# A cross-attention kernel: another order of its start, and the values' copy moved in its loop

## The chip, the cores and the metric

The kernel runs on one NeuronCore of a Trainium2 chip. A core has TensorE (PE: matrix products into PSUM, its accumulator memory of eight banks), VectorE (DVE), ScalarE (ACT), GpSimd (POOL) and SyncE (SP, which here only issues DMAs), and each works through a program of its own; they meet at semaphores. The metric is the device time of one execution in microseconds (us), the median of several.

## The reference

One layer over x (512 tokens of 512 features) and a context of 8192 tokens of 384 features. Cross-attention over the context comes first, and all that this text speaks of is in it; a self-attention with ALiBi bias and a routed feed-forward layer of 8 experts follow. All in float32:

```python
q = (layernorm(x) @ Wq + bq)            # 16 heads of 32
k = (ctx @ Wk + bk)                     # 8192 keys
v = (ctx @ Wv + bv)
attn = softmax(clip(q @ k.T * 32**-0.5, -1e4, 1e4))
x = x + (attn @ v) @ Wo + bo
x = x + self_attention(layernorm(x));  x = x + routed_ffn(layernorm(x))
```

## The kernel before

`cross_attention` works through the context in 16 blocks `b` of 512 keys. A block has 4 groups `g`, each of 4 heads (128 rows of features), and a group 4 units `c` of 128 keys. One unit is: two pairs of score matmuls (`scores`, L322), their exponentials on ACT (`exps`, L427, two heads each), the sum of the exponentials into `den_acc` on DVE (L549), and later the product with the values (`weighted`, L329, four narrow matmuls side by side). No maximum is subtracted; a test behind the loop sends rare cases down another path.

Accuracy comes from splitting float32 numbers into a high and a low float32r half. The context halves are made by ACT (`ctx_high`, L431) and POOL (`ctx_low`, L185), the weights' halves at the start by ACT (L437, L439) and DVE (L511, L514). A projection of keys (L303) or values (L300) is then 9 matmuls (3 slices by high·high, high·low, low·high). Keys and queries are copied by DMA so that both halves stand above each other in 128 partitions: `k_stack` (8 DMAs a group, from `stack`) and the queries' stack in `wide` (`stack_q`), so that one matmul does both halves.

The order inside a group is written out by hand. PE's list of a group in the loop: eight slots `q` of scores (two matmuls each), and between them the 9 value matmuls and 9 key matmuls of the group two further on, cut by the tuples `v_cuts` and `k_cuts`; then the 16 `weighted` matmuls of the group before. The values' and keys' products share PSUM bank 7: the keys' first matmul waits until ACT has copied the values out (`v_kept`, `keep_v`, L406 in even and L408 in odd blocks), and the next values' first one until DVE has taken the keys' low half (`kl_kept`, `keep_kl`, L495). ACT's list of a group: eight exponentials, behind the fourth the copy `keep_v`, behind the eighth the keys' high half `keep_kh` (L416). DVE's: four sums, and between them `keep_o` (L507, out of bank 6) and `keep_kl`. The scores go round the six banks 0 to 5, so that slot `q` waits for the exponential of slot `q - 3`. SP issues the stacks and the loads of the context.

Before the first group stand: the loads; the first two groups' values and keys; the layer norm of x (`vector_moments` L64, `scalar_roots` L72, `vector_normalise` L79), its transposes (L87) and their copies (L95, L100); the queries' projection (L361, 16 full float32 matmuls, each of two passes); for each of 4 groups of queries three DVE operations (L527, L530, L532); and the queries' stack, groups 0 and 1 from SP, 2 and 3 from POOL.

## Time and profile before

| | us |
|---|---|
| median of three runs | 1201.88 (1199.6 to 1202.46) |
| profiled execution, its time | 1199.75 |
| its span, first to last instruction | 1198.1 |
| busy: PE, DVE, ACT, POOL | 1110.0, 956.0, 802.2, 241.0 |
| granted clock of TensorE, mean of the span | 0.971 |

The profile is of one execution. A row of the timeline gives the start in us from the span's start, the time from the first start to the last end of the merged instructions, the engine, the line, the operation, what it writes and reads, how many, and in brackets how long the engine was idle ahead of it and what ended that. Matmuls overlap: a row of six lasts less than six rows of one. PEld is the weight load ahead of a matmul. A granted clock of 1.00 is 2.4 GHz, of 0.5 it is 1.2 GHz.

### The profile page before, as it was taken

The page shows a single profiled execution, that of the slowest core. Times are in us where ns is not written, and L with a number is a line of the kernel's source. Part 1 is how long each engine was busy: PE and PEld are TensorE (multiplying, and loading weights), DVE is VectorE, ACT ScalarE, POOL GpSimd, SP SyncE. Part 2 cuts the span into 40 slices and gives each one's busy share as a digit, 9 for nine tenths or more (in the row PEclk, how much of TensorE's full clock was granted, in tenths as well). Part 3 has the DMA queues.
Part 4 walks back from the last instruction along what each step waited for, and adds up shares of the span by engine and source line. Part 5 has one row for each costly group of instructions (what it writes and reads, how often), then busy time and mean ns, then how long its engine had stood idle before and what let it go on. Part 6 is the DMA issues. An engine that isn't in the chain of part 4 may idle for free. (4 is left out here: it accounts for less than half of the span.)

```text
span 1198.1 us, 17376 instructions
## 1 busy us (share of the span) xinstructions
PE 1110.0 (93%) x6005; PEld 726.1 (61%) x6005; DVE 956.0 (80%) x701; ACT 802.2 (67%) x923; POOL 241.0 (20%) x189
## 2 busy tenths in 40 slices
PE   5699999999999999999999999987799649999997
PEld 3365656565656565656565666632575548888885
DVE  3388888989888889888898888896514568888886
ACT  4277777777768687777686877662446227777775
POOL 2101201102012011020120120002630114544454
PEclk9799999999999999999999999999799869999999
DMA  7852534343535444434344343316580369999991
GB/s 228 188 138 73 129 100 104 100 106 96 131 71 130 101 100 105 116 88 120 84 117 114 87 119 84 98 44 222 104 178 18 141 262 382 363 370 339 360 358 61
DMA packets 73018, 183.58 MB, mean 153 GB/s; under 512 B 13868, under 2 KB 14892, under 8 KB 64191
## 3 DMA queue, kind: packets, MB, share of 16 engines
q1 hardware_dynamic: 68400, 170.16, 47.9%
q0 software_dynamic: 4576, 12.91, 4.2%
q8 instruction: 22, 0.36, 0.1%
q14 instruction: 20, 0.16, 0.0%
HBM read 101.07 MB, written 5.41 MB: 89 GB/s over the span
## 5 line engine op out<-in xcount | busy, mean ns | idle before, releaser
L549 DVE TENSOR_TENSOR den_acc<-den_acc,probs 128x2048 f32<-128x2048 f32 x220 | 511.1, 2323 | 87.7 <-ACT probs L427 80.3
L427 ACT ACTIVATE probs<-psum 128x1024 f32<-128x1024 f32 x448 | 428.4, 1051 | 208.3 <-PE psum L322 205.4
L322 PE MATMUL psum<-wide,k_stack 128*128 128x512 f32 x1024 | 296.4, 401 | 12.4 <-issue 10.6
L322 PEld LDWEIGHTS psum<-wide,k_stack 128*128 128x128 f32 x1024 | 187.5, 189 | 106.6 <-issue 63.4
L185 POOL TENSOR_TENSOR ctx_l<-ctx_raw,ctx_h 128x512 fp32r<-128x512 f32 x48 | 94.1, 1976 | 606.1 <-ACT ctx_h L431 606.1
L329 PE MATMUL psum<-probs,v 128*32 128x512 f32 x1792 | 207.0, 599 | 4.0 <-DVE o_acc L507 4.0
L1704 DVE TENSOR_TENSOR wsplit_l<-w,wsplit_h 128x2048 fp32r<-128x2048 f32 x68 | 154.1, 2285 | 4.2 <-ACT wsplit_h L1700 3.8
L1700 ACT CAST wsplit_h<-w 128x2048 fp32r<-128x2048 f32 x68 | 129.7, 1910 | 15.7 <-PE psum L2036 15.7
L329 PEld LDWEIGHTS psum<-probs,v 128*32 128x32 f32 x1792 | 51.8, 110 | 123.4 <-issue 118.1
L300 PE MATMUL psum<-wv_h,ctx_h 128*128 128x512 f32 x192 | 76.3, 397 | 12.8 <-DVE wv_l L511 12.1
L303 PE MATMUL psum<-ctx_h,wk_h 128*128 128x512 f32 x192 | 81.6, 425 | 4.7 <-ACT v L406 1.9
L549 DVE TENSOR_TENSOR den_acc<-den_acc,x 128x2048 f32<-128x2048 f32 x32 | 79.6, 2489 | 0.1
L300 PE MATMUL psum<-wv_l,ctx_h 128*128 128x512 f32 x192 | 75.8, 395 | 0.0
L300 PE MATMUL psum<-wv_h,ctx_l 128*128 128x512 f32 x192 | 75.5, 393 | 0.0
L303 PE MATMUL psum<-ctx_h,wk_l 128*128 128x512 f32 x192 | 75.3, 392 | 0.0
L303 PE MATMUL psum<-ctx_l,wk_h 128*128 128x512 f32 x192 | 74.8, 389 | 0.0
L427 ACT ACTIVATE x<-psum 128x1024 f32<-128x1024 f32 x64 | 64.5, 1065 | 0.0
L303 PEld LDWEIGHTS psum<-ctx_h,wk_h 128*128 128x128 f32 x192 | 35.9, 187 | 36.3 <-ACT v L408 15.9
L2036 PE MATMUL psum<-wsplit_h,xg_l 128*128 128x512 f32 x132 | 51.8, 393 | 0.0
L2036 PE MATMUL psum<-wsplit_l,xg_h 128*128 128x512 f32 x132 | 51.7, 392 | 0.0
L2036 PE MATMUL psum<-wsplit_h,hT_h 128*128 128x512 f32 x128 | 51.6, 403 | 0.0
L2036 PE MATMUL psum<-wsplit_h,xg_h 128*128 128x512 f32 x132 | 51.5, 390 | 0.0
(243 smaller groups left out, 1429.7 us busy)
## 6 DMA issues: line engine op xcount, KB each, us to landing
w<-in_w SPq DMA_DIRECT2D x68, 1024.0 KB, 7.1
k_stack<-k_split SPq DMA_DIRECT2D x504, 128.0 KB, 2.7
ctx_raw<-in_ctxT SPq DMA_DIRECT2D x16, 768.0 KB, 4.8
q_stack_s<-qh_s SPq DMA_DIRECT2D x8, 256.0 KB, 5.8
k_stack_s<-khl_s POOLq DMA_DIRECT2D x8, 256.0 KB, 7.2
x_in<-in_x SPq DMA_DIRECT2D x1, 1024.0 KB, 10.4
wq<-in_Wq SPq DMA_DIRECT2D x1, 1024.0 KB, 11.0
k_stack<-k_split_second SPq DMA_DIRECT2D x8, 128.0 KB, 2.7
```

What stands on the lines that cost most here:

```text
L185: pool.tensor_tensor(cl[par][:, k, :], craw[par][:, k, :], ch[par][:, k, :].bitcast(F32), ALU.subtract).then_inc(cl_done, 1)
L300: last = pe.matmul(v_bank(b * G + g), c[:, k, cols], w[:, k, :], start=(m == 0), stop=(m == 8))
L303: last = pe.matmul(bank(ps, 7), w[:, k, cols], c[:, k, :], start=(m == 0), stop=(m == 8))
L322: last = pe.matmul(sbank(2 * (q % SP) + j), ks[:, g % 2, 2 * pair + j, c * P:c * P + P], qs[:, 2 * pair + j, g, :], start=True, stop=True)
L329: last = pe.matmul(ps[D * j:D * j + D, 6 * 512:7 * 512], v_place(par, c, g)[:, D * j:D * j + D], pr[(g * CB + c) % RING][:, j, :], start=( ...
L427: act.activation(pr[i % RING][:, 2 * pair:2 * pair + 2, :], ps[:, at * 1024:at * 1024 + 1024], ACT.Exp).then_inc((ea_done, eb_done)[pair], 1)
L549: dve.tensor_tensor(dacc[:, g, :, :], dacc[:, g, :, :], pr[i % RING][:, :, :], ALU.add).then_inc(den_added, 1)
L1700: act.copy(wh[i % HC][:, :, :], raw[i][:, :, :]).then_inc(wh_done, 1)
L1704: dve.tensor_tensor(wl[i % HC][:, :, :], raw[i][:, :, :], wh[i % HC][:, :, :].bitcast(F32), ALU.subtract).then_inc(wl_done, 1)
L2036: mm = pe.matmul(out, x[a][:, xcols, :], w[b], start=False, stop=(last and m == 2))
```

## The change

At the start, x and the identity are loaded first and the values' weights last; 34 small matmuls on a tile of ones (`WARM`) run ahead of the transposes; the queries' projection comes first, with the first group's keys behind its first quarter and the second group's behind its last; the values of groups 0, 1 and 2 and the keys of group 2 move into the first group's slots (`first_products`). All queries' stacks are issued by POOL (groups 0, 1 and then 2 with 3), the keys' stacks by SP. ACT's tables for the square root and the exponential are loaded by two tiny activations ahead of their use, and POOL's context halves wait for the layer norm.

In the loop, the value matmuls stand behind slots 1 and 2 in place of 2 and 3, the key matmuls behind slots 4 to 7, and ACT's copy of the values stands behind the third exponential of a group in place of the fourth. At the end the last group's weighted sum goes to bank 7 and so no longer waits for `keep_o` of the group before.

```diff
+WARM = 34
...
-qh, ql = [[at(f"{n}{i}", [P, 2, T], place + j * size // 2, F32R) for i, place in enumerate((pr_at, oacc_at))]
+qh, ql = [[at(f"{n}{i}", [P, 2, T], place + j * size // 2, F32R) for i, place in enumerate((pr_at + 4 * size, oacc_at))]
...
-        return bank(ps, 6 if isinstance(m, int) and m < 2 else 7)
+        return bank(ps, 6 if isinstance(m, int) and m in (0, 2) else 7)
...
+    def stack_q(eng, g, n, done):
+        eng.wait_ge(q_split, g + n)
...
+        sp.dma_start(x, d["x"].rearrange("(t p) c -> p t c", p=P)).then_inc(x_in, 16)
+        sp.dma_start(s.ident[:, :], d["ident"]).then_inc(ident_in, 16)
         sp.dma_start(craw[0], ctxT[:, :, 0:KB]).then_inc(ctx0_in, 16)
+        sp.dma_start(wk_raw, d["Wk"].rearrange(rows, p=P)).then_inc(wk_in, 16)
+        sp.dma_start(wq, d["Wq"].rearrange(rows, p=P)).then_inc(wq_in_q_out, 16)
+        sp.dma_start(s.cols[:, :], d["cols"]).then_inc(small_in, 16)
         sp.dma_start(wv_raw, d["Wv"].rearrange(rows, p=P)).then_inc(wv_in, 16)
-        sp.dma_start(wk_raw, d["Wk"].rearrange(rows, p=P)).then_inc(wk_in, 16)
-        sp.dma_start(x, d["x"].rearrange("(t p) c -> p t c", p=P)).then_inc(x_in, 16)
-        sp.dma_start(s.ident[:, :], d["ident"]).then_inc(small_in, 16)
-        sp.dma_start(s.cols[:, :], d["cols"]).then_inc(small_in, 16)
-        sp.dma_start(wq, d["Wq"].rearrange(rows, p=P)).then_inc(wq_in_q_out, 16)
         sp.dma_start(craw[1], ctxT[:, :, KB:2 * KB]).then_inc(ctx_loaded, 16)
-        stack(0, 0)
-        stack(0, 1)
-        stack_q(sp, 0, (0, 1), q_stacked_first)
+        stack(sp, 0, 0)
...
         pool.memset(s.eps[:, :], EPS).then_inc(consts, 1)
-        pool.memset(s.ones[:, :], 1.0)
+        pool.memset(s.ones[:, :], 1.0).then_inc(consts, 1)
+        pool.wait_ge(s.ln.xn_done, NT)
         for k in range(NK):
             ctx_low(pool, 0, 0, k)
+        stack_q(pool, 0, 1, q_stacked_first)
+        stack_q(pool, 1, 1, q_stacked_second)
+        stack_q(pool, 2, 2, q_stacked_pool)
         for k in range(NK):
             ctx_low(pool, 1, 1, k)
-        stack_q(pool, 2, (0, 1), q_stacked_pool)
...
+                if isinstance(m, int) and m < 3:
+                    done, n = {"v0": (None, 0), "v1": (kl_kept, 2), "v2": (v_kept, 1),
+                               "k0": (None, 0), "k1": (kl_kept, 1), "k2": (v_kept, 2)}[f"{kind}{m}"]
+                    if n:
+                        pe.wait_ge(done, n)
...
-                pe.wait_ge(v_kept, 2)
+                pe.wait_ge(v_kept, 3)
...
-        pe.wait_ge(w_low, 1)
-        product(0, 0, "v", 0, 0, 9)
-        pe.wait_ge(w_low, 2)
-        product(0, 0, "k", 0, 0, 9)
-        product(0, 0, "v", 1, 0, 9)
-        product(0, 0, "k", 1, 0, 9)
-        pe.wait_ge(small_in, 32)
+        pe.wait_ge(consts, 2)
+        for _ in range(WARM):
+            pe.matmul(bank(ps, 5, P), s.ones[:, :], s.ones[:, :], start=True, stop=True)
+        pe.wait_ge(ident_in, 16)
         s.ln.tensor_turn(pe, 0, xn)
         pe.wait_ge(wq_in_q_out, 16)
         s.ln.wait_kept(pe, 0)
         for g in range(G):
...
                 last = pe.matmul(bank(ps, g), wq[:, k, g * P:g * P + P], xnT[:, k, :],
                                  start=(k == 0), stop=(k == NC - 1))
             last.then_inc(q_done, 1)
-        pe.wait_ge(q_copied, 2 * G - 1)
+            if g == 0:
+                pe.wait_ge(cl_done, NK)
+                pe.wait_ge(w_low, 1)
+                product(0, 0, "k", 0, 0, 9)
+        product(0, 0, "k", 1, 0, 9)
+        pe.wait_ge(q_copied, 3)
         pe.wait_ge(q_stacked_first, 16 * 2 * HG)
+        def first_products(q):
+            for kind, g, lo, hi in ((), (("v", 0, 0, 5),), (("v", 0, 5, 9),), (("v", 1, 0, 5),),
+                                    (("v", 1, 5, 9),), (("v", 2, 0, 4),), (("v", 2, 4, 9),),
+                                    (("k", 2, 0, 9),))[q]:
+                if kind == "v" and g + lo == 0:
+                    pe.wait_ge(w_low, 2)
+                product(0, 0, kind, g, lo, hi)
...
+                    if first and par == 0 and g == 1:
+                        pe.wait_ge(q_stacked_second, 2 * 16 * HG)
...
-                    v_cuts = (0, 0, 0, 5, 9, 9, 9, 9, 9)
-                    k_cuts = (0, 0, 0, 0, 0, 0, 3, 6, 9)
+                    v_cuts = (0, 0, 4, 9, 9, 9, 9, 9, 9)
+                    k_cuts = (0, 0, 0, 0, 0, 3, 5, 7, 9)
                     for q in range(2 * CB):
+                        if first and par == 0 and g == 0 and q == 1:
+                            pe.wait_ge(q_copied, 2 * G - 1)
                         scores(b, g, q // 2, q % 2)
+                        if first and par == 0 and g == 0:
+                            first_products(q)
+                            continue
...
-        pe.wait_ge(o_kept, NB * G - 1)
+        pe.wait_ge(kl_kept, NB * G)
         for c in range(CB):
             pe.wait_ge(eb_done, NB * U - CB + c + 1)
-            weighted(1, G - 1, c)
+            weighted(1, G - 1, c, 7)
...
+        act.wait_ge(consts, 1)
+        act.activation(early[:, 0:1], s.eps[:, :], ACT.Sqrt)
+        s.ln.scalar_roots(act, 0)
         act.wait_ge(ctx0_in, 16)
         for k in range(NK):
             ctx_high(0, k)
+        act.wait_ge(wk_in, 16)
+        act.copy(wk[0][:, :, :], wk_raw).then_inc(w_high, 1)
+        s.ln.scalar_keep(act, 0, xnT)
         act.wait_ge(wv_in, 16)
         act.copy(wv[0][:, :, :], wv_raw).then_inc(w_high, 1)
-        act.wait_ge(wk_in, 16)
-        act.copy(wk[0][:, :, :], wk_raw).then_inc(w_high, 1)
-        act.wait_ge(consts, 1)
-        s.ln.scalar_roots(act, 0)
-        act.wait_ge(small_in, 32)
-        keep_v(0, 0, 0)
+        act.activation(early[:, 1:2], s.eps[:, :], ACT.Exp)
+        act.wait_ge(small_in, 16)
         keep_kh(0, 0)
-        keep_v(0, 0, 1)
-        keep_kh(0, 1)
-        s.ln.scalar_keep(act, 0, xnT)
         act.wait_ge(ctx_loaded, 16)
         for k in range(NK):
             ctx_high(1, k)
+        keep_kh(0, 1)
...
-                    exps(b, i, 1)
-                    if c == 1:
+                    if first and par == 0 and g == 0:
+                        if c > 0:
+                            keep_v(0, 0, c - 1)
+                    elif c == 1:
                         if g < 2:
                             keep_v(b, par, g + 2)
                         elif not end:
                             keep_v(b + 1, 1 - par, g - 2)
+                    exps(b, i, 1)
...
-        dve.wait_ge(w_high, 1)
-        dve.tensor_tensor(wv[1][:, :, :], wv_raw, wv[0][:, :, :].bitcast(F32), ALU.subtract)\
-           .then_inc(w_low, 1)
-        dve.wait_ge(w_high, 2)
-        dve.tensor_tensor(wk[1][:, :, :], wk_raw, wk[0][:, :, :].bitcast(F32), ALU.subtract)\
-           .then_inc(w_low, 1)
         dve.wait_ge(x_in, 16)
         s.ln.vector_moments(dve, 0, x)
         s.ln.vector_normalise(dve, 0, x, xn)
-        keep_kl(0, 0)
-        keep_kl(0, 1)
+        dve.wait_ge(w_high, 1)
+        dve.tensor_tensor(wk[1][:, :, :], wk_raw, wk[0][:, :, :].bitcast(F32), ALU.subtract)\
+           .then_inc(w_low, 1)
         s.ln.vector_keep(dve, 0, xnT)
+        dve.wait_ge(small_in, 16)
         for g in range(G):
...
             dve.wait_ge(q_copied, 2 * g + 2)
             dve.tensor_tensor(ql[g // 2][:, g % 2, :], qf[:, g, :], qh[g // 2][:, g % 2, :].bitcast(F32),
                               ALU.subtract).then_inc(q_split, 1)
+            if g == 0:
+                keep_kl(0, 0)
+        keep_kl(0, 1)
+        dve.wait_ge(w_high, 2)
+        dve.tensor_tensor(wv[1][:, :, :], wv_raw, wv[0][:, :, :].bitcast(F32), ALU.subtract)\
+           .then_inc(w_low, 1)
...
-        keep_o(NB - 1, G - 1)
+        keep_o(NB - 1, G - 1, 7)
```

Three places as the programs have them. PE, inside a group of the loop, from the second part of the value product to the first key matmul (L300/L307 values, L303/L310 keys, L322/L329 scores). Before:

```order
L322 MATMUL psum<-wide,k_stack 128x512 [waits ea_done]
L322 MATMUL psum<-wide,k_stack 128x512
L300 MATMUL psum<-wv_h,ctx_l 128x512
L300 MATMUL psum<-wv_h,ctx_h 128x512
L300 MATMUL psum<-wv_l,ctx_h 128x512
L300 MATMUL psum<-wv_h,ctx_l 128x512
L322 MATMUL psum<-wide,k_stack 128x512 [waits eb_done]
L322 MATMUL psum<-wide,k_stack 128x512
L322 MATMUL psum<-wide,k_stack 128x512 [waits ea_done]
L322 MATMUL psum<-wide,k_stack 128x512
L303 MATMUL psum<-ctx_h,wk_h 128x512 [waits v_kept]
```

And after:

```order
L329 MATMUL psum<-wide,k_stack 128x512 x2
L307 MATMUL psum<-wv_l,ctx_h 128x512
L307 MATMUL psum<-wv_h,ctx_l 128x512
L307 MATMUL psum<-wv_h,ctx_h 128x512
L307 MATMUL psum<-wv_l,ctx_h 128x512
L307 MATMUL psum<-wv_h,ctx_l 128x512
L329 MATMUL psum<-wide,k_stack 128x512 [waits ea_done]
L329 MATMUL psum<-wide,k_stack 128x512
L329 MATMUL psum<-wide,k_stack 128x512 [waits eb_done]
L329 MATMUL psum<-wide,k_stack 128x512
L310 MATMUL psum<-ctx_h,wk_h 128x512 [waits v_kept]
```

The value product ends behind slot 2 in place of slot 3; four score matmuls stand between it and the first key matmul, as before.

ACT, in the same group: the exponentials (L427/L452, named by the `probs` buffer they write) and the copy of the values (L408/L433). Before:

```order
L427 ACTIVATE probs1<-psum 128x1024 [waits den_added,pv_done,sa_ready]
L427 ACTIVATE probs1<-psum 128x1024 [waits sb_ready]
L408 COPY v<-psum 128x4x128 [waits pv_done,v_made]
L427 ACTIVATE probs2<-psum 128x1024 [waits den_added,pv_done,sa_ready]
L427 ACTIVATE probs2<-psum 128x1024 [waits sb_ready]
```

And after:

```order
L452 ACTIVATE probs1<-psum 128x1024 [waits den_added,pv_done,sa_ready]
L433 COPY v<-psum 128x4x128 [waits pv_done,v_made]
L452 ACTIVATE probs1<-psum 128x1024 [waits sb_ready]
L452 ACTIVATE probs2<-psum 128x1024 [waits den_added,pv_done,sa_ready]
L452 ACTIVATE probs2<-psum 128x1024 [waits sb_ready]
```

The copy has moved one exponential ahead.

DVE, at the start, from the layer norm's last step to the first group of queries. Before:

```order
L79 TENSOR_SCALAR xn_54<-x_in,ln_mv,ln_rstd 128x512 [waits ln_rstd_done]
L79 TENSOR_SCALAR xn_54<-x_in,ln_mv,ln_rstd 128x512 x3
L495 SCALAR_TENSOR_TENSOR k_split<-psum,cols,k_split 128x512 [waits kh_kept]
L495 SCALAR_TENSOR_TENSOR k_split_second<-psum,cols,k_split_second 128x512 [waits kh_kept]
L95 COPY xnT_56<-psum 128x512 [waits ln_turned] x2
L527 TENSOR_SCALAR x<-psum,cols 128x512 [waits q_done]
L530 CAST qh_62<-x 128x512 [waits q_copied]
L532 TENSOR_TENSOR ql_64<-x,qh_62 128x512 [waits q_copied]
```

And after:

```order
L80 TENSOR_SCALAR xn_54<-x_in,ln_mv,ln_rstd 128x512 [waits ln_rstd_done]
L80 TENSOR_SCALAR xn_54<-x_in,ln_mv,ln_rstd 128x512 x3
L541 TENSOR_TENSOR wk_l<-wk_raw,wk_h 128x1536 [waits w_high]
L96 COPY xnT_56<-psum 128x512 [waits ln_turned] x2
L549 TENSOR_SCALAR x<-psum,cols 128x512 [waits q_done,small_in]
L552 CAST qh_62<-x 128x512 [waits q_copied]
L554 TENSOR_TENSOR ql_64<-x,qh_62 128x512 [waits q_copied]
L522 SCALAR_TENSOR_TENSOR k_split<-psum,cols,k_split 128x512 [waits kh_kept]
```

The low half of the keys' weights now stands between the layer norm and the copies of its transposes, and the first keys' low half behind the first queries; the values' weights' low half (L560) comes last before the sums.

## Rows read from the trace of the kernel before

**Rows 1.** Busy time by stretch: start, loop up to group 62, its last groups, the rest.

```profile
0.00:50.68 50.68, 26.36 (x84) 15.51 (x85) 19.05 (x31) 13.71 (x18) 12.29 (x21) 0.92 0.74 204
50.68:73.45 22.77, 22.59 (x100) 15.28 (x100) 16.61 (x10) 17.26 (x20) 0.00 (x0) 0.87 0.60 150
73.45:786.04 712.59, 707.87 (x3965) 429.87 (x3961) 626.57 (x361) 532.95 (x642) 86.63 (x42) 1.00 0.42 104
786.04:816.06 30.02, 23.11 (x132) 8.23 (x128) 21.91 (x13) 14.88 (x16) 0.00 (x0) 0.94 0.15 36
816.06:1198.10 382.04, 330.08 (x1733) 257.18 (x1733) 271.91 (x288) 223.39 (x227) 142.13 (x126) 0.93 0.72 248
```

**Rows 2.** Timeline of PE, one group of the loop and the next one's start.

```profile
418.02 1.65 PE L322 MATMUL psum<-wide,k_stack 128*128 128x512 f32 x6
419.51 0.39 PE L300 MATMUL psum<-wv_h,ctx_h 128*128 128x512 f32 x1
...
423.10 0.50 PE L303 MATMUL psum<-ctx_h,wk_h 128*128 128x512 f32 x1
423.44 0.40 PE L303 MATMUL psum<-ctx_h,wk_l 128*128 128x512 f32 x1
...
429.84 0.50 PE L322 MATMUL psum<-wide,k_stack 128*128 128x512 f32 x1
```

**Rows 3.** Timeline of ACT and DVE in the same group.

```profile
418.79 3.78 ACT L427 ACTIVATE probs<-psum 128x1024 f32<-128x1024 f32 x4 [2.80 <-PE psum L322]
420.76 2.29 DVE L549 TENSOR_TENSOR den_acc<-den_acc,probs 128x2048 f32<-128x2048 f32 x1 [1.05 <-ACT probs L427]
422.43 0.62 ACT L406 COPY v<-psum 128x512 f32<-128x512 f32 x1
...
428.83 2.71 DVE L549 TENSOR_TENSOR den_acc<-den_acc,x 128x2048 f32<-128x2048 f32 x1
```

**Rows 4.** Waits in the loop, 73.45 to 786: total, times, longest.

```profile
PEld psum L303 <- ACT v L408: 15.9, 32, 0.6
PEld psum L303 <- ACT v L406: 14.1, 28, 0.6
```

**Rows 5.** Timeline of the start, ACT, DVE and PE.

```profile
6.07 1.66 ACT L431 CAST ctx_h<-ctx_raw 128x512 fp32r<-128x512 f32 x3 [3.87 <-DMA ctx_raw<-in_ctxT]
...
10.11 1.47 ACT L439 CAST wk_h<-wk_raw 128x1536 fp32r<-128x1536 f32 x1 [0.55 <-DMA wk_raw<-in_Wk]
12.02 1.75 DVE L514 TENSOR_TENSOR wk_l<-wk_raw,wk_h 128x1536 fp32r<-128x1536 f32 x1
...
13.68 2.46 DVE L64 BATCH_NORM_STATS2 ln_stats<-x_in 128x6 f32<-128x512 f32 x4
...
16.50 1.28 ACT L72 ACT_TABLE_LOAD   x1 [4.92 <-DVE ln_mv L67]
...
18.34 1.92 DVE L79 TENSOR_SCALAR xn<-x_in,ln_mv,ln_rstd 128x512 f32<-128x512 f32 x4
...
24.77 1.29 DVE L95 COPY xnT<-psum 128x512 f32<-128x512 f32 x2
...
26.16 13.97 PE L361 MATMUL psum<-xnT,wq 128*128 128x512 f32 x32 [1.10 <-DVE xnT L95]
...
50.71 2.90 PE L322 MATMUL psum<-wide,k_stack 128*128 128x512 f32 x6 [10.58 <-issue]
```

**Rows 6.** DMAs: a load to its landing; the stretch of the queries' stack.

```profile
qT_d<-x SPq DMA_DIRECT2D x1, 1024.0 KB, 19.0
...
42.50:62.00 19.50, 11.29 (x37) 8.68 (x38) 5.44 (x3) 8.23 (x10) 4.32 (x8) 0.65 0.88 212
```

**Rows 7.** Timeline of the end of the loop, DVE and PE.

```profile
808.95 0.68 DVE L507 TENSOR_TENSOR o_acc<-o_acc,psum 128x512 f32<-128x512 f32 x1
809.68 4.25 PE L329 MATMUL psum<-probs,v 128*32 128x512 f32 x24 [3.95 <-DVE o_acc L507]
...
815.09 0.69 DVE L507 TENSOR_TENSOR o_acc<-o_acc,psum 128x512 f32<-128x512 f32 x1 [5.46 <-PE psum L329]
```

More of the change, by code:

```diff
@@ L186, in ctx_low, with stack @@
                                        ALU.subtract).then_inc(cl_done, 1)
-                def stack_q(eng, g, halves, done):
-                    eng.wait_ge(q_split, g + 2)
-                    for j in range(HG):
-                        for half in halves:
-                            src = (qh, ql)[half][g // 2][D * j:D * j + D, :, :].bitcast(F32)
-                            eng.dma_start(qs[64 * half:64 * half + 64, j, g:g + 2, :].bitcast(F32)
+                def stack(eng, b, g):
+                    m = b * G + g
+                    eng.wait_ge(kl_kept, m + 1)
+                    if not (isinstance(m, int) and m < 2):
+                        eng.wait_ge(sb_ready, m * CB - CB)
+                    for j in range(HG):
+                        for half in range(2):
+                            eng.dma_start(ks[64 * half:64 * half + 64, g % 2, j, :].bitcast(F32),
+                                          k_halves(m)[D * j:D * j + D, :, :].bitcast(F32)).then_inc(k_stacked[g], 16)
+                def stack_q(eng, g, n, done):
+                    eng.wait_ge(q_split, g + n)
+                    for j in range(HG):
+                        for half in range(2):
+                            src = (qh, ql)[half][g // 2][D * j:D * j + D, g % 2:g % 2 + n, :].bitcast(F32)
+                            eng.dma_start(qs[64 * half:64 * half + 64, j, g:g + n, :].bitcast(F32)
                                           .rearrange("p g t -> p (g t)"),
-                                          src.rearrange("p g t -> p (g t)").unsqueeze(1).broadcast_to([D, 2, 2 * T]))\
+                                          src.rearrange("p g t -> p (g t)").unsqueeze(1).broadcast_to([D, 2, n * T]))\
                                .then_inc(done, 16)
@@ L200, in _ @@
                 def _(sp):
-                    def stack(b, g):
-                        m = b * G + g
-                        sp.wait_ge(kl_kept, m + 1)
-                        if not (isinstance(m, int) and m < 2):
-                            sp.wait_ge(sb_ready, m * CB - CB)
-                        for j in range(HG):
-                            for half in range(2):
-                                sp.dma_start(ks[64 * half:64 * half + 64, g % 2, j, :].bitcast(F32),
-                                             k_halves(m)[D * j:D * j + D, :, :].bitcast(F32)).then_inc(k_stacked[g], 16)
                     def load(b, par):
@@ L238, in blocks @@
                             b = it * 2 + par
-                            stack(b, 2)
-                            stack(b, 3)
+                            stack(sp, b, 2)
+                            stack(sp, b, 3)
                             if not last:
@@ L243, in blocks @@
                             if not (last and par == 1):
-                                stack(b + 1, 0)
-                                stack(b + 1, 1)
+                                stack(sp, b + 1, 0)
+                                stack(sp, b + 1, 1)
                     blocks(0)
@@ L324, in scores, with weighted @@
                         last.then_inc((sa_ready, sb_ready)[pair], 1)
-                    def weighted(par, g, c):
+                    def weighted(par, g, c, at=6):
                         for j in range(HG):
-                            last = pe.matmul(ps[D * j:D * j + D, 6 * 512:7 * 512],
+                            last = pe.matmul(ps[D * j:D * j + D, at * 512:at * 512 + 512],
                                              v_place(par, c, g)[:, D * j:D * j + D], pr[(g * CB + c) % RING][:, j, :],
@@ L407, in keep_v @@
                         else:
-                            act.copy(vb[:, :, g, :], bank(ps, 7).rearrange("p (q n) -> p q n", n=P)).then_inc(v_kept, 1)
+                            act.copy(vb[:, :, g, :], v_bank(b * G + g).rearrange("p (q n) -> p q n", n=P)).then_inc(v_kept, 1)
                     def keep_kh(b, g):
@@ L497, in keep_kl, with keep_o @@
                                                  ALU.subtract).then_inc(kl_kept, 1)
-                    def keep_o(b, g):
+                    def keep_o(b, g, at=6):
                         dve.wait_ge(pv_done, b * U + g * CB + CB)
@@ L506, in keep_o @@
                         dve.wait_ge(o_kept, b * G + g)
[L507 removed]
+                        dve.tensor_tensor(oacc[:, g, :], oacc[:, g, :], bank(ps, at),
                                           ALU.add).then_inc(o_kept, 1)
[L510 to L515 removed]
                     dve.wait_ge(x_in, 16)
```

11 lines of the change are left out of this document (5 added, 6 removed).

## The prediction

> **What bounds the kernel now.** I read the busy time by stretch first [rows 1]. PE is busy 707.87 of the 712.59 us between the starts of group 2 and group 62 at a granted clock of 1.00: 60 groups of 11.88 us, bound by PE's list. Ahead of them lie 73.45 us in which PE has work for under 50, behind them 30.02 us in which it has 23.11, then 382 us of other layers whose code stays. So three places can give time: start, loop, end of the loop.
>
> Then the timeline of one group. PE's matmuls follow each other every 0.227 us (six scores and the refill behind the narrow products take 1.49 from 418.02 to 419.51, so the refill is 0.13) [rows 2]. A group is 34 such matmuls and 16 narrow ones. The first key matmul should start 21 matmuls in, at 418.02 + 0.13 + 21 x 0.227 = 422.92; it starts at 423.10, and the second, due at 423.15, at 423.44 [rows 2]. The gap is 0.30 us. It comes from ACT: the copy of the values runs 422.43 to 423.05, and PE goes on 0.05 later [rows 3, 2]. The value product had ended at 0.13 + 16 x 0.227 + 0.39 = 4.15 into the group, but ACT stood in the fourth exponential until 4.41 (four exponentials from 418.79 to 422.43, 0.91 each). The waits show that it is so in all of the 60 groups: 28 and 32 waits of PE's weight load on that copy [rows 4]. Were each like this one, the period would be 11.82 (418.02 to 429.84); the mean of 11.88 says that half of them lose 0.13 more, so 0.37 on average.
>
> **The loop.** In the new list the value product ends after 15 matmuls: 0.13 + 14 x 0.227 + 0.39 = 3.70 into the group. ACT's third exponential leaves its slot at 0.77 + 3 x 0.91 = 3.50, so the copy, now next in line, starts at 3.74 and ends at 4.35. The first key matmul is due after 19: at 4.44. The wait of 0.30 to 0.43 is covered, by 0.09. That is less than the 0.23 by which a weight load runs ahead of its matmul, so part of the refill (0.34 in place of 0.23 between the first two key matmuls [rows 2]) may stay: 0 to 0.12 a group. The period then is between 11.82 - 0.30 = 11.51 and 11.63; I take 11.57, the middle, since the 0.09 lies between both. Gain: 60 x (11.88 - 11.57) = **18.4 us**, between 15 and 22.
>
> What is queued behind the moved copy: five exponentials. The fourth starts about 0.5 behind the copy, at 4.2 in place of 3.5, and ends at 5.2; PE's slot 6 is the first to want its bank, at 0.13 + 26 x 0.227 = 6.0. DVE's second sum wants it at 2.74 + 2.29 + 0.6 = 5.6. Both are in time, and the eighth ends at 8.9, where it did. Next in line is DVE: 420.76 to 431.54 is 10.8 us of work and 1.05 idle [rows 3]; at 11.57 it still has 0.75. The value product claims bank 7 0.45 earlier, at 1.0, when DVE's key operation of the group before has long ended (it precedes the last sum, which starts at 10.8 of 11.8 [rows 3]).
>
> **The end of the loop.** The last weighted sum waited 3.95 us for `keep_o`, which stood behind DVE's last sums, and then ran at the lower of the two clock levels for a stretch [rows 7, 1]. In bank 7 it follows the sum of the group before at once and is done before DVE gets to either `keep_o`. DVE's two, from 808.95 at 0.68 each, end at 810.3; the second ended at 815.78 [rows 7]. Gain **5.5 us**, 5 to 6: DVE's chain up to 808.95 is the cover and doesn't move.
>
> **The start.** Loads: the first of 768 KB had landed at 6.07, and ones of this size come 2.0 us apart (6.07 to 10.11 for two) [rows 5]. x, a third larger and now first, lands at 6.8. Its moments take 2.8 (13.68 to 16.50), the table load of 1.28 has gone ahead, root and reciprocal take 0.6, the four products 1.92 [rows 5]: done at 12.1. ACT meanwhile makes the context's high half (9.9 to 11.5) and the keys' weights' high half (1.47, to 13.0); DVE's low half of them takes 1.75 and stands ahead of the copies of the transposes (1.29) [rows 5]. With 0.25 kept for POOL's subtractions, which run beside it, PE can start the projection at 16.3; it started at 26.16. From there PE has 13.8 of projection and 18 key matmuls, 4.1: to 34.2.
>
> The clock costs something there: PE is idle from about 12.7 to 16.3. At the end of the loop an idle time of 3.95 was followed by 24 narrow matmuls in 4.25 us, the next 8 in 1.4 [rows 7], where PE does them at about 0.11 each: 1.8 lost. I take 1.7: first scores at 35.9. The 34 new matmuls are each a quarter as wide as a pass of the projection, of two passes: 0.22 at full clock, twice that at half, 7 to 15 us from 1.2 on. In the first case they end before the transposes are due, in the second they cost up to 1.5.
>
> Then the values' weights. Their low half is DVE's last operation before the sums, behind the second group's keys: 35.9 + 1.4 (two 512-wide operations, 0.62 and 0.68 [rows 3, 7]) + 1.75 = 39.1. The first value matmul, behind slot 1, waits for it. After that 48 of the first group's 52 matmuls are left, 10.9 us: group 1 starts at 50, and by its own 11.6 and one more wait for the keys' low half (0.6) group 2 at 62.2.
>
> Last, the transfers. With both queues at work the DMA engines were 0.88 busy at 212 GB/s [rows 6]. From the split of the first queries at about 23.6 on, 1.05 MB of queries and 1.05 MB of keys need 10 us and a latency of 2: 35.5, level with PE. From about 36 on the rest of the second queries' stack (0.6 MB), queries 2 and 3 (2.1), the second keys (1.05), `qT_d` (1.05) and the third keys (1.05) are 5.9 MB: 28 us, so group 2 gets its keys at about 64. It is the later of the two, and I take 64. Gain 73.45 - 64 = **9.5 us**; 13 if the transfers hide and the clock holds, 3.5 if they take 6 longer (`qT_d` alone needed 19.0 from issue to landing [rows 6]).
>
> The Trainium skill has a rule against this part ("DMA: Bandwidth & Descriptors", "Issuing engines are not separate DMA queues"): DMAs from several engines run on the same 16 DMA engines, and a second queue saves only the time of the issue. The row of 0.88 busy at 212 GB/s agrees, and the sum of bytes above goes by it. Were the two queues' rates to add, group 2 would start at 62.2. A second rule ("SBUF — State Buffer", "Who interferes with whom") says that DVE's fast copies can keep GpSimd from writing descriptors, and the first queries' stack now is issued by GpSimd beside DVE's casts. No row here shows it. By an estimate from that rule, each query group's cast and subtraction, some 1.1 us, would hold up the issue once: 1 to 2 us later for the first scores.
>
> **Sum.** 1199.75 (the profiled execution; the runs' median is 1201.88, 0.2% more) - 18.4 - 5.5 - 9.5 = 1166.4. I say 1167.
>
> **Rivals.**
>
> *The copy's wait stays.* The cover in the loop is 0.09 us out of a chain of five links (refill, value product, ACT's slot, copy, weight load). If ACT's third exponential or the copy comes a few tenths later than I add up, the keys' wait is as long as before. For: the margin is thinner than the 0.13 by which half of the groups differ. Against: in those groups the exponentials start late, and ACT then has its slot at 3.63, still before 3.70. Time: 1199.75 - 5.5 - 9.5 = 1185. This is also how the change would fail to do what it says.
>
> *The start is bound by transfers.* The two queues share the engines, SP's keys wait behind `qT_d`, and group 2 starts at 70. Loop and end as forecast: 1199.75 - 3.5 - 18.4 - 5.5 = 1172. For it speaks that `qT_d` took 19.0 us; against, that these transfers now begin 12 us earlier.
>
> *Slower: the copy blocks the exponentials.* It stands at the head of ACT's list and holds five exponentials. If the value product ends late by x, all five move. PE's slot 6 has 0.8 us to spare; beyond, every microsecond is lost 60 times. To eat the other gains (15 us) too, a group would have to last 12.13, 0.62 over what PE's list needs, so x of 1.4: the product would have to end at 5.1. At x = 2 it is 1199.75 - 15 + 60 x (12.7 - 11.88) = 1234. Nothing in the group delays the product so far, since slot 2 waits for nothing and bank 7 is free.
>
> **Chances.** Forecast 0.75 (its own range 1160 to 1175), wait stays 0.12, transfers 0.09, blocked exponentials 0.04. The range of 1160 to 1181 holds the forecast with its ends, the transfers' case and a loop that keeps a good half of its wait. A measurement tells from no change what exceeds 0.3%, 3.6 us. Faster 0.94, the first three cases less a little for what I have not seen; same 0.02; slower 0.04.
>
> **What would show it.** Right: groups 11.51 to 11.63 us apart, the weight load's wait on the copy under 0.15; the copy starting about 0.05 behind the last value matmul, not behind an exponential; first projection matmul near 16.3, first scores near 36, a PE wait of 2 to 3 us on the values' weights' low half, group 2 at 64; at the end of the loop no PE idle before the last weighted sum. Wrong: a period still near 11.8, or DVE with no idle time left in a group, or group 2 later than 70.

## The result, and the profile after

The changed kernel takes 1185.8 us (median of 4 runs, 1183.2 to 1187.6) against 1201.8 in runs of the kernel before beside it: a ratio of 0.987, 95% interval 0.984 to 0.989. The forecast was 1167, in a range of 1160 to 1181. The direction was right, the size wrong: the sum had 33.4 us of gain against the profiled execution before (1199.75), and 13.0 came. The profiled execution took 1186.75 us, its span is 1185.1.

Busy time by stretch, of after, cut at the same events as [rows 1]. Columns: stretch, its length, then busy time (and instructions) of PE, PEld, DVE, ACT and POOL, granted clock, DMA share, GB/s.

```profile
0.00:45.12 45.12, 31.59 (x135) 21.48 (x135) 18.45 (x31) 11.78 (x17) 22.26 (x37) 0.90 0.76 218
45.12:72.02 26.90, 26.26 (x118) 18.56 (x118) 16.13 (x10) 18.82 (x22) 0.00 (x0) 0.91 0.52 145
72.02:775.22 703.20, 703.20 (x3964) 429.95 (x3960) 628.97 (x361) 539.80 (x642) 82.31 (x42) 1.00 0.42 105
775.22:799.53 24.31, 21.19 (x132) 7.98 (x128) 22.06 (x13) 14.88 (x16) 0.00 (x0) 1.00 0.18 45
799.53:1185.10 385.57, 330.89 (x1733) 258.31 (x1733) 272.84 (x288) 223.36 (x227) 140.53 (x126) 0.93 0.71 245
```

| stretch | before | forecast | after | miss |
|---|---|---|---|---|
| to group 2 | 73.45 | 64 | 72.02 | 8.0 |
| groups 2 to 62 | 712.59 | 694.2 | 703.20 | 9.0 |
| end of the loop | 30.02 | 24.5 | 24.31 | -0.2 |
| the rest | 382.04 | 382.0 | 385.57 | 3.5 |

The misses add up to 20.3, which is 1186.75 less the 1166.4 of the sum. The columns for the loop show PE busy in all 703.20 us; the gap of 4.7 us before [rows 1] is closed.

One group, PE. Timelines have start, duration, instruction, count, and in brackets the idle time ahead with what ended it.

```profile
400.09 1.20 PE L329 MATMUL psum<-wide,k_stack 128*128 128x512 f32 x4
...
402.52 0.40 PE L307 MATMUL psum<-wv_l,ctx_h 128*128 128x512 f32 x1
...
403.45 0.40 PE L307 MATMUL psum<-wv_h,ctx_l 128*128 128x512 f32 x1
403.68 1.07 PE L329 MATMUL psum<-wide,k_stack 128*128 128x512 f32 x4
404.60 0.50 PE L310 MATMUL psum<-ctx_h,wk_h 128*128 128x512 f32 x1
404.94 0.39 PE L310 MATMUL psum<-ctx_h,wk_l 128*128 128x512 f32 x1
...
411.84 1.20 PE L329 MATMUL psum<-wide,k_stack 128*128 128x512 f32 x4
```

ACT in the same group:

```profile
400.86 2.88 ACT L452 ACTIVATE probs<-psum 128x1024 f32<-128x1024 f32 x3 [2.90 <-PE psum L329]
403.96 0.59 ACT L431 COPY v<-psum 128x512 f32<-128x512 f32 x1 [0.22 <-PE psum L307]
404.44 4.70 ACT L452 ACTIVATE probs<-psum 128x1024 f32<-128x1024 f32 x5
```

Waits on the copy from 72 to 775 (total, times, longest), against 15.9 and 14.1 of [rows 4]:

```profile
PEld psum L310 <- ACT v L433: 7.4, 32, 0.3
PEld psum L310 <- ACT v L431: 6.7, 28, 0.3
```

Two things can be read. The copy does what the change wants: it starts 0.11 behind the last value matmul (403.45 + 0.40), not behind a fourth exponential, and the first key matmul comes on the beat, 0.92 behind the four scores from 403.68. Only the second is late, 0.34 behind the first. But the beat itself is slower. From the value matmul at 402.52 to the one at 403.45, four places further on, pass 0.93: 0.232 each. Before, they followed each other every 0.227 [rows 2].

The start of after, DVE, PE and SP's queue, against [rows 5]:

```profile
6.22 2.47 DVE L65 BATCH_NORM_STATS2 ln_stats<-x_in 128x6 f32<-128x512 f32 x4 [6.22 <-DMA x_in<-in_x]
...
15.75 5.37 PE L364 MATMUL psum<-xnT,wq 128*128 128x512 f32 x8 [2.80 <-DVE xnT L96]
...
24.82 12.50 SPq L201 DMA_DIRECT2D k_stack<-k_split  x8
37.36 14.15 SPq L201 DMA_DIRECT2D k_stack<-k_split_second  x8
45.12 2.05 PE L329 MATMUL psum<-wide,k_stack 128*128 128x512 f32 x4 [9.52 <-DMA k_stack<-k_split]
```

The DMA engines from 24.8 to 45, by queue (packets, MB, share of the engines' time), against [rows 6]. q0 carries GpSimd's DMAs, q1 SP's:

```profile
DMA packets 1813, 4.45 MB, mean 220 GB/s; under 512 B 459, under 2 KB 459, under 8 KB 1813
...
q0 software_dynamic: 1145, 3.36, 75.2%
q1 hardware_dynamic: 668, 1.10, 21.3%
```

PE was ready for the first scores at 35.6 and stood 9.52 us: the first keys' stack was not there. In the 20 us, 1.10 MB of 4.45 went to SP's queue and 3.36 to GpSimd's. Of those 3.36, the first queries' stack is 1.05 at most; the other 2.3 MB or more are queries that PE wants later. In before, SP had issued the same eight DMAs with GpSimd's queue empty, in 5.22 us in place of 12.50:

```profile
20.95 5.22 SPq L211 DMA_DIRECT2D k_stack<-k_split  x8
```

The end of the loop, against [rows 7]:

```profile
791.14 6.22 PE L336 MATMUL psum<-probs,v 128*32 128x512 f32 x56
...
797.76 1.48 DVE L534 TENSOR_TENSOR o_acc<-o_acc,psum 128x512 f32<-128x512 f32 x2
```

The last two groups' weighted sums, 56 matmuls on `probs` and 8 on `x` behind them, run without a stop, where the last had waited 3.95 us.

### The profile page after: what moved, and what is told of

It is laid out like the page before. It is cut to its first block and busy times, and to the rows that moved or that the text cites. A ratio compares the mean times of both kernels' runs of the same rounds, so it can differ in the third digit from the quotient of the medians.

```text
span 1185.1 us, 17523 instructions
## 1 busy us (share of the span) xinstructions
PE 1113.1 (94%) x6073; PEld 736.3 (62%) x6073; DVE 958.5 (81%) x701; ACT 808.6 (68%) x924; POOL 245.1 (21%) x205
## 5 line engine op out<-in xcount | busy, mean ns | idle before, releaser
L452 ACT ACTIVATE probs<-psum 128x1024 f32<-128x1024 f32 x448 | 427.0, 1035 | 173.7 <-PE psum L329 173.7
L329 PE MATMUL psum<-wide,k_stack 128*128 128x512 f32 x1024 | 307.8, 402 | 11.3 <-DMA k_stack<-k_split 9.5
L329 PEld LDWEIGHTS psum<-wide,k_stack 128*128 128x128 f32 x1024 | 187.4, 189 | 106.7 <-issue 61.9
L188 POOL TENSOR_TENSOR ctx_l<-ctx_raw,ctx_h 128x512 fp32r<-128x512 f32 x48 | 91.4, 1925 | 592.7 <-ACT ctx_h L456 582.3
L310 PE MATMUL psum<-ctx_h,wk_h 128*128 128x512 f32 x192 | 80.8, 421 | 0.0
L307 PE MATMUL psum<-wv_h,ctx_h 128*128 128x512 f32 x192 | 76.4, 398 | 0.6 <-DVE k_split L522 0.6
L307 PE MATMUL psum<-wv_l,ctx_h 128*128 128x512 f32 x192 | 76.5, 398 | 0.0
L307 PE MATMUL psum<-wv_h,ctx_l 128*128 128x512 f32 x192 | 76.2, 397 | 0.0
L310 PE MATMUL psum<-ctx_l,wk_h 128*128 128x512 f32 x192 | 75.8, 395 | 0.0
L310 PE MATMUL psum<-ctx_h,wk_l 128*128 128x512 f32 x192 | 75.8, 395 | 0.0
L452 ACT ACTIVATE x<-psum 128x1024 f32<-128x1024 f32 x64 | 63.0, 1061 | 0.0
L2064 PE MATMUL psum<-wsplit_h,hT_l 128*128 128x512 f32 x128 | 50.2, 392 | 0.0
```

The lines of the kernel that those rows point to most:

```text
L188: pool.tensor_tensor(cl[par][:, k, :], craw[par][:, k, :], ch[par][:, k, :].bitcast(F32), ALU.subtract).then_inc(cl_done, 1)
L307: last = pe.matmul(v_bank(b * G + g), c[:, k, cols], w[:, k, :], start=(m == 0), stop=(m == 8))
L310: last = pe.matmul(bank(ps, 7), w[:, k, cols], c[:, k, :], start=(m == 0), stop=(m == 8))
L329: last = pe.matmul(sbank(2 * (q % SP) + j), ks[:, g % 2, 2 * pair + j, c * P:c * P + P], qs[:, 2 * pair + j, g, :], start=True, stop=True)
L452: act.activation(pr[i % RING][:, 2 * pair:2 * pair + 2, :], ps[:, at * 1024:at * 1024 + 1024], ACT.Exp).then_inc((ea_done, eb_done)[pair], 1)
L2064: mm = pe.matmul(out, x[a][:, xcols, :], w[b], start=False, stop=(last and m == 2))
```

## The experiments

Three questions were open. Why is the beat of PE's matmuls slower? Is the small wait left at the second key matmul worth anything? Who holds up the first keys? The theory for the first was the new tile `early` (two floats for the table loads), which lies in SBUF ahead of `v`, the context, `probs` and moves them by 32 bytes. The rival was the new order of work. For the third, the theory was the division of the DMA engines between the queues, and the rival that PE's start is set by the sum of all bytes, whatever the order. Twelve kernels were run. All ratios are to the kernel before, with 95% intervals.

### Place of the tiles

**e1_pad64**, after with the tile grown to 64 bytes:

```diff
-early = sb(ctx, "early", [P, 2])
+early = sb(ctx, "early", [P, 16])
```

> The changed kernel with the small tile early made 64 bytes wide instead of 8, so that everything allocated behind it (values, context halves, exponentials) starts 64 bytes further than in the kernel before instead of 32. In the changed kernel the projection matmuls of the loop follow each other every 0.232 us, before it was 0.227. Theory A, the 32 bytes are the cause: the pitch is 0.227 again, a group lasts 11.60 to 11.63 us instead of 11.72, total 6 to 8 us less than the changed kernel, about 1179. Rival B, the pitch comes from the new order of PE's list: nothing changes, about 1186.

**e2_shift32**, before with such a tile and nothing else:

```diff
+shift = sb(ctx, "shift", [P, 2])
 vb = sb(ctx, "v", [P, CB, G, P])
```

> The kernel before with an unused tile of 8 bytes ahead of the values' tile, which moves everything behind it by 32 bytes; nothing else. Theory A (the place costs PE pitch): projection matmuls of the loop every 0.232 us, a group 0.1 us longer, total 5 to 8 us more than before, about 1208. Rival B (the order costs it): no difference, 1201.

**e3_loop_only**, before with the loop's change alone: the two rows of cuts, and the copy's place (the branches around `keep_v` are left out here).

```diff
-v_cuts = (0, 0, 0, 5, 9, 9, 9, 9, 9)
-k_cuts = (0, 0, 0, 0, 0, 0, 3, 6, 9)
+v_cuts = (0, 0, 4, 9, 9, 9, 9, 9, 9)
+k_cuts = (0, 0, 0, 0, 0, 3, 5, 7, 9)
...
 exps(b, i, 0)
-exps(b, i, 1)
 if c == 1:
     keep_v(...)
+exps(b, i, 1)
```

> The kernel before with the loop's part alone: the new cuts of PE's list and the copy of the values behind the third exponential; no new tile, old start, old end. Theory A: pitch 0.227, the copy ends 4.35 to 4.4 into a group, groups 11.55 to 11.63 apart, 15 to 19 us less than before, about 1184. Rival B (the order makes the matmuls slower): groups 11.72 apart, 9 us less, about 1192.

**e5_early_last**, after with `early` behind `probs`, so that it moves nothing. **e6_loop_shift32**: e3 with the tile of e2.

> The changed kernel with the small tile early allocated behind all others, so that every tile of the loop lies where it lay before; the 64 bytes of e1 had not brought the pitch back, and the loop's change alone in e3 had 0.227 and groups of 11.62. Theory A2 (any move of the context's tiles costs, by 32 or by 64 bytes): pitch of the projection matmuls 0.227, groups 11.62 apart, loop 697 to 698 us instead of 703. Rival B2 (something else of the changed kernel, such as its bank for the values or its start, makes them slower): pitch 0.232, 703.

> The loop's change alone (e3) with an unused tile of 8 bytes ahead of the values' tile, which moves it and all behind it by 32 bytes. Theory A2: pitch 0.232, groups 11.72 apart, loop 703. Rival B2: as e3, 0.227 and 697.

**e7_loop_allshift**: e3 with the tile ahead of the weights instead, so that weights, `k_stack`, `k_split`, `v`, context and `probs` all move by 32 bytes together. **e11_shift128**: e3 with a tile of 128 bytes ahead of `v`.

> The loop's change alone (e3) with the unused 8 bytes ahead of the weights' tiles, so that weights, stacked keys, values and context all move by 32 bytes and keep their distances; only the stacked queries stay. If it is the place of the context relative to the weights: pitch 0.227, loop 697. If it is where a tile starts by itself: 0.232, loop 703.

> The loop's change alone (e3) with an unused tile of 128 bytes ahead of the values' tile. In e6 a move of 32 bytes took the pitch of the projection matmuls from 0.227 to 0.233 and the loop from 697.35 to 703.21; in e1 64 bytes did the same. If the place counts by 128 bytes: 697, as unmoved. If any move costs, or the count is larger: 703.

Measured: e1 1182.8 (0.986, 0.983 to 0.990), e2 1203.0 (1.002, 1.000 to 1.003), e3 1187.9 (0.989, 0.986 to 0.991), e5 1182.6 (0.983, 0.980 to 0.986); e6 1197.9, e7 1194.1 and e11 1195.5, one run each. The loop from group 2 to group 62 in each profile; the first number behind the stretch is its length. e3, e5, e6, e7 and e11 in this order (the same view has 703.00 for e1 and 714.72 for e2):

```profile
76.46:773.81 697.35, 697.35 (x3965) 429.89 (x3961) 626.47 (x361) 538.90 (x642) 88.61 (x42) 1.00 0.43 106
```
```profile
75.73:773.05 697.32, 697.32 (x3964) 429.89 (x3961) 628.56 (x361) 538.61 (x642) 82.20 (x42) 1.00 0.42 106
```
```profile
76.65:779.86 703.21, 703.21 (x3965) 430.00 (x3961) 628.97 (x361) 539.78 (x642) 82.35 (x42) 1.00 0.42 106
```
```profile
76.31:778.56 702.25, 702.25 (x3964) 430.00 (x3960) 628.69 (x361) 540.17 (x642) 82.17 (x42) 1.00 0.42 106
```
```profile
74.95:779.80 704.85, 704.85 (x3965) 430.81 (x3961) 630.21 (x361) 540.77 (x642) 82.14 (x42) 1.00 0.42 105
```

The pairs settle it. Without the shift, the old start (e3) and the new (e5) give 697.3 both; with the shift, old start (e6) and new (after) give 703.2 both. So 5.9 us of the loop belong to the place of the tiles and none to the start or the new order. The whole program's time shows it less well: e5 is 3.2 us under after and their intervals overlap; in its profile a start 3.7 us longer takes up most of the gain. At e3 the same four value matmuls are back at the old beat:

```profile
404.22 0.39 PE L300 MATMUL psum<-wv_l,ctx_h 128*128 128x512 f32 x1
...
405.12 0.39 PE L300 MATMUL psum<-wv_h,ctx_l 128*128 128x512 f32 x1
```

0.90 for four. Moves by 64 bytes (e1) and by 128 (e11) cost the same or more, against what was expected of e1 (0.227 again, about 1179). Moving weights and keys along (e7) wins back 1.0 of the 5.9 us (702.25). So neither a step of 64 or 128 bytes nor the distance between the weights and the data explains it. In the old order (e2) the shift costs 2.1 us in the loop and 0.2% (0 to 0.3) in the time, where 5 to 8 us were expected: the waits of the weight load on the copy fell from 30.0 us to 25.2, so they took up most of the rest. Why one place is slower than another stays open.

### The wait that is left, and what the cuts need

**e8_keys_old_cuts**: e5 with the keys' old cuts, so the first key matmul stands behind slot 5, two matmuls later. **e12_cuts_only**: before with the new cuts, the copy left where it was.

> e5 with the key product cut as before (3, 3, 3 behind slots 5, 6, 7), the values' cuts and the copy's place as changed: the first key matmul is due two score matmuls later, 4.9 into a group in place of 4.4, and the copy ends at 4.45. Theory E (the copy ends just too late for the weight load that runs ahead, which costs the refill of 0.11 in most groups): the waits on the copy vanish, groups 11.51 to 11.54 apart, loop 691 to 692, 5 us less than e5. Rival: the refill belongs to the switch from scores to keys and stays: as e5.

> The kernel before with the new cuts of PE's list alone, the copy of the values still behind the fourth exponential. By my sum ACT comes out of the fourth exponential at 4.41 to 4.54 into a group, the copy ends at 5.0 to 5.15, the first key matmul is due at 4.44: the wait is 0.6 to 0.7 in place of 0.30 to 0.43, groups 11.82 to 11.95 as before or up to 0.1 longer, loop 712 to 716. Rival (the cuts do most of the gain, the copy's place little): loop under 703.

Measured: e8 1174.3 (0.978, 0.976 to 0.981); e12 1270.3, one run. The loop of e8, and below it that of e12:

```profile
72.83:764.01 691.18, 691.18 (x3965) 434.45 (x3961) 631.37 (x361) 538.98 (x642) 82.24 (x42) 1.00 0.43 107
```
```profile
76.05:854.45 778.40, 710.17 (x3964) 430.29 (x3961) 646.75 (x361) 545.37 (x642) 82.00 (x42) 1.00 0.38 95
```

e8's period is 11.52, which is the lower end of the prediction's 11.51 to 11.63. Its waits list has no line for the weight load behind the copy any more, and the second key matmul follows the first after 0.22:

```profile
411.77 0.39 PE L310 MATMUL psum<-ctx_h,wk_h 128*128 128x512 f32 x1
411.99 0.39 PE L310 MATMUL psum<-ctx_h,wk_l 128*128 128x512 f32 x1
```

So the late refill had cost 6.1 us of 697.3: 0.10 a group. PE had stood nowhere in that time by the profile; what it showed was the weight load's waits of 0.2 to 0.3.

e12 costs 66 us in the loop, against an expectation of a loop like before. One of its groups, PE, then ACT:

```profile
442.83 1.07 PE L322 MATMUL psum<-wide,k_stack 128*128 128x512 f32 x4
445.04 0.50 PE L303 MATMUL psum<-ctx_h,wk_h 128*128 128x512 f32 x1 [1.14 <-ACT v L406]
```
```profile
443.49 1.02 ACT L427 ACTIVATE probs<-psum 128x1024 f32<-128x1024 f32 x1 [0.55 <-PE psum L322]
444.41 0.58 ACT L406 COPY v<-psum 128x512 f32<-128x512 f32 x1
```

The whole value product now stands ahead of slot 3, so the fourth exponential gets its scores only at 443.49; the copy follows behind it to 444.99, and the keys follow the copy. The expectation had moved the copy's input earlier and forgotten that the exponential in front of it moves later. The two halves of the loop's change are one: the cuts lose 66 us alone and gain 15 with the copy.

### The queues at the start

**e4_hold**: after, with GpSimd's second to fourth query stacks held until the first keys' stack has landed.

```diff
 stack_q(pool, 0, 1, q_stacked_first)
+pool.wait_ge(k_stacked[0], SD)
 stack_q(pool, 1, 1, q_stacked_second)
 stack_q(pool, 2, 2, q_stacked_pool)
```

> The changed kernel, but GpSimd issues the stacks of the second, third and fourth group of queries only when the first group's stacked keys have landed. Theory C (SyncE's keys were starved by GpSimd's later stacks, which share the DMA engines): the first keys land at 35 to 37 us instead of 45, first scores at 36 to 37, at full clock or nearly, group 2 starts at 62 to 66 instead of 72: 6 to 10 us less, 1176 to 1180. Rival D (keys are slow because SyncE's DMAs are slow beside any other, or the total bytes set it): first scores at 43 or later, total within 3 us of the changed kernel.

**e9_hold_both**: e8 with this hold and a second, `pool.wait_ge(k_stacked[1], SD)`, ahead of the last stack. **e10_hold_and_fill**: e9 with 12 more matmuls on the tile of ones behind the transposes.

> e8 with two holds on GpSimd: the second queries' stack waits until the first stacked keys have landed (as e4), the third and fourth queries' stack until the second keys have. e4 brought the first scores to 35.9 us but its second keys then landed at 59.9, behind both of GpSimd's stacks. Theory C (GpSimd's transfers take the engines from SyncE's keys whenever both are under way): first keys at 35 to 37, second at 46 to 50, group 1 at 50 to 51, third keys at 61 to 66, group 2 at 63 to 67, total 5 to 9 us under e8, about 1167. Rival D (the sum of bytes decides, a hold only moves the wait): group 2 at 70 or later, total as e8, 1174.

> e9 with 12 more of the small matmuls on ones between the transposes and the projection, where PE was idle for 2.8 us and the granted clock was at half for 3.4 to 6.8 us in three of four profiles of this start. Theory F (that idle time takes the clock down and costs 1.7 to 3.4 us at the first scores): full clock through the projection, first scores at 34 to 35, group 2 1 to 2 us earlier than e9 where e9's clock fell, and the runs lie closer together. Rival: the transfers set group 2 in any case, the same as e9.

Measured: e4 1185.7 (0.988, 0.986 to 0.990), e9 1170.8 (0.974, 0.972 to 0.976), e10 1167.5 (0.971, 0.968 to 0.974). e4, PE and POOL:

```profile
35.87 0.52 POOL L210 DMA_DIRECT2D wide<-qh  x1 [7.41 <-DMA k_stack<-k_split]
35.89 1.09 PE L330 MATMUL psum<-wide,k_stack 128*128 128x512 f32 x4
...
60.04 2.05 PE L330 MATMUL psum<-wide,k_stack 128*128 128x512 f32 x4 [7.78 <-DMA k_stack<-k_split_second]
...
73.57 1.20 PE L330 MATMUL psum<-wide,k_stack 128*128 128x512 f32 x4
```

The first scores start at 35.89, where the forecast had them, with nothing changed but GpSimd's issues. But the held stacks now meet the second keys: group 1 waits 7.78, group 2 starts at 73.57, and the time is that of after, not the 1176 to 1180 that were expected. Theory C is right for the first keys, and the rival for the total: one hold moves the wait by a group. With both (e9), PE's two stretches are

```profile
0.00:34.04 34.04, 29.14 (x134) 20.32 (x135) 16.01 (x29) 10.98 (x16) 10.20 (x18) 1.00 0.70 218
34.04:64.44 30.40, 25.44 (x119) 17.90 (x119) 19.52 (x11) 18.81 (x23) 13.11 (x19) 0.94 0.85 208
```

and group 2 starts at 64.44 (64.55 in e10), where the four profiles without a hold have 72.02 (after), 64.95 (e1), 75.73 (e5) and 72.83 (e8). So the holds reach what an unheld start reaches at its best. What they remove is PE's wait for the first keys: it was 9.52, 4.50, 11.98 and 11.12 us in those four, and there is none in e4, e9 and e10.

```profile
64.44 1.16 PE L331 MATMUL psum<-wide,k_stack 128*128 128x512 f32 x4 [1.99 <-DMA k_stack<-k_split]
```

The third keys then come 1.99 us late for group 2. Against e8, 5 to 9 us were expected; the medians show 3.5, and the two intervals just touch. Of the 8.4 us that e9's profile has at group 2 it loses 2.0 in the loop (693.19 against 691.18: its first group ran at a granted clock of 0.87 and took 13.55) and 4.1 in the rest of the program (387.6 against 383.5). While SP stacks the first keys (23.4 to 33.8) the queues in e9 have

```profile
q0 software_dynamic: 384, 1.05, 45.0%
q1 hardware_dynamic: 640, 1.05, 41.4%
```

202 GB/s: each queue moved its one stack of 1.05 MB. The rate is no better than in after; what has changed is whose bytes it moves. SP's eight DMAs, issued and landed, of after and of e9 (their issues' durations in ns, min, median, max; then from issue to landing in us):

```profile
L201 SPq DMA_DIRECT2D k_stack<-k_split x8: 692/1405/2805, 24.8 to 34.5; - x8
...
DMA to landing us min/median/max: 4.0/6.4/10.5
```
```profile
L201 SPq DMA_DIRECT2D k_stack<-k_split x8: 598/822/1696, 23.4 to 30.6; - x8
...
DMA to landing us min/median/max: 3.1/4.4/6.0
```

So SP is slowed twice: each DMA takes longer, and with it the next one's issue. GpSimd, on the other side, issued its first 16 in two runs of eight, one every 0.5 us, and never slowed.

The fill of e10 shows nothing at the start: group 2 at 64.55 against 64.44, first scores at 34.90 against 34.04. The clock was at its full level up to the first scores in both profiles, so they don't test what the fill is worth where it falls; nor do the runs lie closer together, as was expected (1164.1 to 1171.1, against 1169.6 to 1172.1). The 3.4 us between the medians are matched in the profiles by the rest (384.3 against 387.6), and the intervals of the two kernels overlap. e10 is the best version that was run, e9 not to be told from it: some 18 us under after, 34 under before.

## Why the prediction was right and wrong

**End of the loop: right.** 5.7 us came, 5.5 was forecast, through the mechanism named: no wait, no stretch at the lower clock.

**Loop: 18.4 forecast, 9.4 measured.** The mechanism was right. The copy starts when forecast but for 0.13 (3.87 into the group against 3.74: 0.06 by the slower beat, and 0.11 behind the product in place of 0.04), no exponential is held up, and the wait is down to less than half. But the prediction's own signs were missed: it is 0.24 a group, not under 0.15, and the period 11.72, not 11.51 to 11.63. Two terms were mis-sized.
- The term "21 matmuls by 0.227" took the beat of [rows 2] as fixed. The edit that adds `early` stood in the diff and was costed at nothing, as two tiny activations; that it moves other tiles was not considered. It measures 5.9 us (e3 against e6, e5 against after).
- The part of the refill, "0 to 0.12 a group", was taken in the middle. It measures 0.10 (e5 against e8). In e3, without the shift, the copy ends at 4.39 and the first key matmul starts at 4.45: the cover was 0.06 in place of 0.09, less than the weight load wants. The period without the shift is 11.62, at the upper end of 11.51 to 11.63. Over 60 groups that is 3.1 us more than at 11.57.

That 1185.8 is almost the 1185 of the rival "the copy's wait stays" is chance: the wait did not stay.

**Start: 9.5 forecast, 1.4 measured.** Up to the projection the steps held: x landed at 6.2 (6.8), the projection began at 15.75 (16.3). The clock's loss came as priced: behind PE's 2.80 us of idle time it was at its lower level from 15.96 to 19.37, which costs half of 3.4. But it isn't there each time: in e9 (below) and e1 the clock stayed at its full level behind 3.56 and 3.55 us of idle time, and the first eight matmuls took 3.67 in place of 5.37. What decides it stays open.

```profile
15.96:19.37 3.41, 3.41 (x5) 1.33 (x5) 0.00 (x0) 2.96 (x3) 0.84 (x1) 0.50 0.31 112
```
```profile
16.09 3.67 PE L366 MATMUL psum<-xnT,wq 128*128 128x512 f32 x8 [3.56 <-DVE xnT L96]
```

The step that failed is "1.05 MB of queries and 1.05 MB of keys need 10 us and a latency of 2: 35.5". The rate was as assumed, 220 GB/s (212). But the sum counted only the bytes that PE wants first. GpSimd issued the next query stacks right behind the first: its queue moved 3.36 MB while the keys got 1.10. The first scores came at 45.1 in place of 35.9, and with the other queue held (e4) at 35.89. How long the wait is differs between profiles with the same code there: first scores at 45.1, 38.8, 49.9 and 46.8 in after, e1, e5 and e8. e1, the shortest, is the one of them whose clock stayed at its full level in the projection; whether the one makes the other wasn't tried. In after the clock fell to its lower level 4.25 us into PE's wait, at 39.85, and stayed there until 5 us after the first scores, which stretched the first group:

```profile
39.85:50.09 10.24, 4.97 (x12) 3.98 (x13) 1.23 (x1) 1.94 (x2) 3.79 (x4) 0.50 0.93 232
```

So the wait of 2 to 3 us on the values' weights' low half never showed in after; it is there where the keys are in time (2.31 in e9). The forecast of 64 for group 2 was right for a start in which the bytes go in the order PE needs them: e9 reaches 64.4, and the keys' transfer is the later of the two there, as summed. It is partly luck that it fits so well, since the first scores came 1.9 earlier than forecast and PE's two groups took 2.1 longer (28.4 in place of 26.3). In after, group 2 starts later than 70, which the prediction had named as a sign of being wrong. The rival "bound by transfers" had the place and nearly the size (group 2 at 70), but put it down to SP's keys behind `qT_d`; the cause was the other queue.

The Trainium skill's rule quoted in the prediction ("DMA: Bandwidth & Descriptors", "Issuing engines are not separate DMA queues") fits the 220 GB/s at 0.97 busy: SP's queue alone had moved 199 GB/s at 0.80 busy in before (23 to 33 us), so two gave a tenth more and not double. The same page of the Trainium skill says under "Queues, rings and completion order" that each DMA engine takes turns between the queues that have work, a packet at a time. Turns alone would give each queue half of the packets. The rows show 1145 packets for 3.36 MB against 668 for 1.10, so SP had 37% of the packets, and they were smaller; it also issued only one DMA each 1.4 us (median). How much each accounts for was not tried. The Trainium skill's second rule ("SBUF — State Buffer", "Who interferes with whom") had given an estimate of 1 to 2 us of delay in GpSimd's issues. It did not show: the first sixteen issues took 0.52 to 0.74 each. Only two of them ran beside a cast of DVE (0.74 at 27.27, 0.58 at 30.95), so this tests it thinly.

**The rest: 0 forecast, 3.5 measured.** No code changed there. Profiles of other kernels with the old start have 385.2 (e2) and 384.8 (e3), those with the new one 383.5 to 387.6: the 382.0 of before is the low end of this spread. One place of the difference is a stretch at the lower clock, 32 us long in after and 22 us (957 to 979, at 0.53) in before:

```profile
940.00:972.00 32.00, 16.40 (x79) 15.36 (x80) 22.07 (x76) 7.58 (x7) 3.57 (x4) 0.57 0.64 245
```

What sets its length wasn't tried. As kernels with the old start have it too, most of these 3.5 us are a miss against one profiled execution, not an effect of the change.

## What to carry to other kernels

Sum the bytes of both DMA queues, not only of those that are wanted first: when two queues run, order what is issued on the other one too, by a wait on what is needed first, and check the next consumer, since a single hold only passes the wait on. Give a matmul's semaphore more cover than none: here 0.06 us ahead of the matmul was too late for its weight load, and two more matmuls of cover were worth 0.10 us a group. And compare the start-to-start time of the same matmuls before and after any edit that allocates memory, before explaining a slower loop by its order.

## What was not expected of the hardware

The place of tiles in SBUF sets the beat of 512-wide fp32r matmuls: 0.227 us at one, 0.232 after a move by 32 bytes of the values, the context and all behind them, and 5.7 to 7.5 us more in the loop after moves of 32, 64 or 128 (703.0 to 704.9 against 697.35). Two queues with DMAs waiting on both divided 220 GB/s into 3.36 and 1.10 MB; SP's eight DMAs of 128 KB took 6.4 us each from issue to landing there (median), 4.4 with the other queue held back.
